# A graph network on one core: unread products and full rows in the first stage, and head scores placed beside the up product

**Profile.** How to read it: one execution, slowest core, us unless ns; L and a number is a source line. 1 busy time by engine, 2 the same in 40 slices (tenths; PEclk the granted TensorE clock), 3 DMA queues, 4 the chain that set the end, 5 groups by cost and what they waited for, 6 DMA issues and landing times.

```text
span 2041.6 us, 26937 instructions
## 1 busy us (share of the span) xinstructions
PE 1885.4 (92%) x8883; PEld 1500.9 (74%) x8961; DVE 1253.4 (61%) x3744; ACT 1031.9 (51%) x2542; POOL 830.0 (41%) x1003
## 2 busy tenths in 40 slices
PE   5777769999999999999999999999999999999996
PEld 3545447777777778777778777777777778888885
DVE  4234355556565777666574867566565877676666
ACT  3243335565565565565565565564565564344431
POOL 4101121344353543444353543443453534455454
PEclk7555559999999999999999999999999999999998
DMA  5000000000000000000000000100000000000001
GB/s 204 30 27 16 16 0 1 0 17 1 6 1 1 16 22 26 25 13 1 6 1 1 16 22 27 37 1 1 6 1 1 11 11 16 6 1 1 0 1 42
DMA packets 31017, 32.28 MB, mean 16 GB/s; under 512 B 1288, under 2 KB 29216, under 8 KB 30880
## 3 DMA queue, kind: packets, MB, share of 16 engines
q1 hardware_dynamic: 29328, 27.27, 4.0%
q10 hardware_dynamic: 1424, 3.28, 0.4%
q0 software_dynamic: 128, 0.02, 0.0%
HBM read 22.17 MB, written 8.39 MB: 15 GB/s over the span
## 4 chain that ended last, share of the span: by engine, by line
PE 71%; ACT 18%; issue 5%; DVE 4%; DMA 1%; POOL 0%; ACTq 0%; POOLq 0%; DVEq 0%
PE bank L846 24%; ACT w L547 7%; PE bank L773 7%; PE bank L689 7%; PE bank L691 6%; PE bank L690 6%; PE bank L810 4%; PE bank L761 3%; PE bank L749 2%; PE bank L730 2%; ACT w L573 2%; ACT L573 2%; PE bank L819 2%; ACT L590 2%; PE bank L737 1%
## 5 line engine op out<-in xcount | busy, mean ns | idle before, releaser
L846 PE MATMUL bank<-w,gelu 128*128 128x256 f32 x3072 | 736.6, 383 | 1.2 <-DVE xs L1141 1.0
L846 PEld LDWEIGHTS bank<-w,gelu 128*128 128x128 f32 x3072 | 565.1, 190 | 103.2 <-issue 30.2
L590 ACT ACTIVATE gelu<-bank,bias 128x512 f32<-128x512 f32 x384 | 266.1, 693 | 555.8 <-PE bank L691 555.1
L689 PE MATMUL bank<-nT_hi,w_hi 128*128 128x512 f32 x768 | 364.7, 475 | 13.2 <-ACT gelu L590 11.8
L691 PE MATMUL bank<-nT_hi,w_lo 128*128 128x512 f32 x768 | 303.6, 395 | 0.0
L690 PE MATMUL bank<-nT_lo,w_hi 128*128 128x512 f32 x768 | 303.5, 395 | 0.0
L404 POOL TENSOR_TENSOR xin<-xin,heads_out 128x256 f32<-128x256 f32 (+1 forms) x52 | 45.6, 876 | 533.0 <-DVE heads_out L1059 533.0
L396 POOL TENSOR_TENSOR rstd_n<-vareps_n,half_neg 128x4 f32<-128x4 f32 x96 | 97.4, 1014 | 341.9 <-DVE vareps_n L1072 341.9
L773 PEld LDWEIGHTS bank<-xh,hT 128*128 128x128 f32 x1024 | 153.9, 224 | 77.0 <-DVE hT L1049 42.3
L547 ACT ACTIVATE w<-w,top,edged 128x128 f32<-128x128 f32 x512 | 204.0, 485 | 0.0
L773 PE MATMUL bank<-xh,hT 128*128 128x34 f32 x1024 | 158.0, 305 | 44.8 <-DVE hT L1049 29.6
(11 more groups left out here) (115 smaller groups left out, 2556.8 us busy)
## 6 DMA issues: line engine op xcount, KB each, us to landing
xin<-in_x_dram SPq DMA_DIRECT2D x16, 512.0 KB, 4.4
out_dram<-xs SPq DMA_DIRECT2D x16, 512.0 KB, 2.8
adj_in<-in_adj_dram SPq DMA_DIRECT2D x16, 256.0 KB, 2.9
xs<-in_L_gnn_W_dram SPq DMA_DIRECT2D x6, 512.0 KB, 10.3
w<-in_L_gnn_W_dram SPq DMA_DIRECT2D x3, 1024.0 KB, 8.6
attw<-in_L_gnn_attn_w_dram ACTq DMA_DIRECT2D x1, 768.0 KB, 9.4
gamma<-in_L_gnn_g_dram ACTq DMA_DIRECT2D x2, 384.0 KB, 12.4
shift<-in_L_gnn_beta_dram ACTq DMA_DIRECT2D x2, 384.0 KB, 13.1
```

Of the source, the lines that this page charges most:

```text
L590: act.activation(gelu[:, e % RG, :], up_bank[f % 2][:, :], ACT.Gelu, bias=bias1[:, l * FT + f:l * FT + f + 1]).then_inc(s_g, 1)
L689: pe.matmul(dst, a_hi, b_hi, start=first, stop=False)
L846: mm = pe.matmul(half(down_bank[g], g), gelu[:, e % RG, c], w2[:, l, f, :], start=f == 0 and g % 2 == 0, stop=f == FT - 1 and g % 2 == 1)
```

**Old kernel.**

| what | value |
|---|---|
| median of three runs | 2040.41 us |
| time of the profiled execution | 2043.31 us |
| its span in the trace | 2041.6 us |
| TensorE matmul busy | 1885.4 us (92%) |
| VectorE, ScalarE, GpSimd busy | 1253.4, 1031.9, 830.0 us |
| mean granted TensorE clock | 0.933 of full |
| granted clock, 50 to 250 us | 0.50 to 0.53 |
| granted clock, 350 to 1950 us | 1.00 |

**Computes.**

```
# stage A, once: attention with H = 8 heads of 32 columns
xp     = x @ W_proj                               # per graph, split into 8 heads
scores = leaky_relu(a_src[i] + a_dst[j] + b_att)  # per head, 128 x 128
scores = where(adj > 0, scores, -1e30)
x      = layernorm(x + relu(softmax(scores) @ xh))
# stage B, L = 3 layers: attention with one head, then a feed-forward block
for l in range(3):
    scores = leaky(x @ attn_w[l, :d] + x @ attn_w[l, d:] + attn_b[l])   # 128 x 128, masked, self edges allowed
    h  = layernorm(x + softmax(scores) @ x) * g1 + beta1
    ff = gelu(h @ W1[l] + b1[l]) @ W2[l] + b2[l]                        # 256 -> 1024 -> 256
    x  = layernorm(h + ff) * g2 + beta2
out = layernorm(x_A + x)
```

**Patch.** In the first stage:
- `keep_warm` issues products of the identity with itself spread to 512 columns, into a PSUM bank whose content nobody reads: three per head, or one per head in slots that also have products for the biases, between the transposes of a head (`turn_head`) and its sum (`head_sum`).
- `weights_bias` is dealt out one column per head slot, where it stood in one block at a slot's end.
- The transposes of `x`, the projection and the rows of the next group come two or three head slots earlier, and the first two heads' scores of the next group are formed at the end of the slot before, no longer at the start of their own.
- The streams of ScalarE follow that order.

In both stages:
- The tiles `sel`, `rows0` and `rows1` have 128 rows where they had 40 and 36, all further rows zero.
- `edge0` and the identity that multiplies it are fp32r where they were bf16.
- The waste tile of `src_dst` has 4 slots of reuse with a wait, where it had 8.

In the steady slots a head's scores (`head_scores`) stand directly behind the up product, ahead of the sum of other heads and of the aggregation.

```
@@ -126,8 +126,9 @@
         prep_col = sb("prep_col", [P, 1])
         ident = sb("ident", [P, P])
         ident_b = sb("ident_b", [P, P], BF16)
+        ident_r = sb("ident_r", [P, P], F32R)
         off_diag = sb("off_diag", [P, P], BF16)
-        KR = 32 + H
+        KR = P
         sel = sb("sel", [KR, H], F32R)
         half_neg = sb("half_neg", [P, G])
 
@@ -135,7 +136,7 @@
         xin = sb("xin", [P, RX, G, D])
         xs = sb("xs", [P, RS, G, D])
         adj_in = sb("adj_in", [P, G, N], I32)
-        edge0 = sb("edge0", [P, RE0, G, N], BF16)
+        edge0 = sb("edge0", [P, RE0, G, N], F32R)
         edge1 = sb("edge1", [P, RE1, G, N], BF16)
         nT_hi, nT_lo = (sb(f"nT_{p}", [P, KD, NG], F32R) for p in ("hi", "lo"))
         gelu = sb("gelu", [P, RG, NG])
@@ -157,8 +158,8 @@
 
 
         sd = sb("sd", [P, 2, 2 * G])
-        sd_waste = sb("sd_waste", [P, 2 * G, D], BF16)
-        rows1 = sb("rows1", [32 + G, P], F32R)
+        sd_waste = sb("sd_waste", [P, 4, D], BF16)
+        rows1 = sb("rows1", [KR, P], F32R)
         w1 = sb("w1", [P, NG])
         pT = sb("pT", [P, NG])
         neg_max1 = sb("neg_max1", [P, G])
@@ -387,7 +388,7 @@
                 pool.wait_ge(s_edge0, k + 1)
                 if k >= RE1:
                     pool.wait_ge(s_z, rank[k - RE1, L - 1] + 1)
-                pool.tensor_tensor(edge1[:, k % RE1, :, :], edge0[:, k % RE0, :, :],
+                pool.tensor_tensor(edge1[:, k % RE1, :, :], f32(edge0[:, k % RE0, :, :]),
                                    spread(off_diag[:, :].rearrange("p (o n) -> p o n", o=1), [P, G, N]),
                                    ALU.mult).then_inc(s_edge1, 1)
 
@@ -598,6 +599,9 @@
                 for f in range(FT):
                     if k is not None:
                         head_exp(k, f // 2, f)
+                    if xk < TEAM and f == 5:
+                        head_rows(xk)
+                    if k is not None:
                         if f % 2 and f < FT - 1:
                             head_leaky(k, f + 1)
                             head_leaky(k, f + 2)
@@ -609,12 +613,13 @@
                         for part in range(KD):
                             nT_part(*after, part)
                     if xk < TEAM:
-                        if f in (3, 4):
-                            xT_part(xk, f - 3)
-                        if f >= 4:
-                            xh_part(xk, f - 4)
-                        if f == 5:
-                            head_rows(xk)
+
+                        if f == 1:
+                            xT_part(xk, 0)
+                        if f == 3:
+                            xT_part(xk, 1)
+                        if 3 <= f < 7:
+                            xh_part(xk, f - 3)
                     if f == 5 and later:
                         exponential(*later)
                 if after:
@@ -695,15 +700,20 @@
             nr = NB + 2 * NK
             pe.transpose(T[:, 0:nr], rows_in, ident[0:nr, 0:nr]).then_inc(s_cols_ps, 1)
 
-            def weights_bias(b):
+            def weights_bias(b, f):
                 l, k = blocks[b]
-                pe.wait_ge(s_cols, 1)
-                pe.wait_ge(s_stage[b % RS], 16 * (b // RS + 1))
+                if f == 0:
+                    pe.wait_ge(s_cols, 1)
+                    pe.wait_ge(s_stage[b % RS], 16 * (b // RS + 1))
                 c = NB + NK + l * KD + k
-                for f in range(FT):
-                    mm = pe.matmul(U1[:, k * NB + l * FT + f:k * NB + l * FT + f + 1],
-                                   stage(b)[:, f * P:(f + 1) * P], cols[:, c:c + 1], start=True, stop=True)
-                mm.then_inc(s_bmm, 1)
+                pe.matmul(U1[:, k * NB + l * FT + f:k * NB + l * FT + f + 1],
+                          stage(b)[:, f * P:(f + 1) * P], cols[:, c:c + 1], start=True, stop=True).then_inc(s_bmm, 1)
+
+            def keep_warm(bank_, n):
+
+                for _ in range(n):
+                    pe.matmul(bank_[:, :], ident_r[:, :],
+                              spread(ident_r[:, :].rearrange("p (o n) -> p o n", o=1), [P, G, P]), start=True, stop=True)
 
             def turn_x(k, part, turned):
 
@@ -744,7 +754,7 @@
                     pe.wait_ge(s_xb_free, 3 * k + 3)
                     pe.wait_ge(s_edge0, k + 1)
                 bank_ = score_bank(k, h)
-                pe.matmul(bank_[:, :], ident_b[:, :], edge0[:, k % RE0, :, :].rearrange("p g n -> p (g n)"),
+                pe.matmul(bank_[:, :], ident_r[:, :], edge0[:, k % RE0, :, :].rearrange("p g n -> p (g n)"),
                           start=True, stop=False)
                 pe.matmul(bank_[:, :], spread(sel[:, h:h + 1], [KR, P]), rows0[:, :], start=False, stop=True)\
                   .then_inc(s_hz, 1)
@@ -784,10 +794,9 @@
                 pe.wait_ge(s_edge1, k + 1)
                 pe.matmul(T[:, :], ident_b[:, :], edge1[:, k % RE1, :, :].rearrange("p g n -> p (g n)"),
                           start=True, stop=False)
-                K = 32 + G
                 for g in range(G):
                     c = slice(g * P, (g + 1) * P)
-                    mm = pe.matmul(T[:, c], spread(sel[0:K, g:g + 1], [K, P]), rows1[:, :],
+                    mm = pe.matmul(T[:, c], spread(sel[:, g:g + 1], [KR, P]), rows1[:, :],
                                    start=False, stop=g == G - 1)
                 mm.then_inc(s_z, 1)
 
@@ -849,18 +858,34 @@
 
             def first_slot(j):
                 k, xk, after, later = early_of(j, 1), either(j, 0, 0), unit(j + 1), unit(j + 2)
+                spare = T if j < -2 else U1
+                if k is None:
+                    for b in weight_blocks(j):
+                        for f in range(FT):
+                            weights_bias(b, f)
                 for f in range(FT):
                     if k is not None:
                         if f == 0:
-                            for h in range(4):
-                                wait(pe, s_hw, k * H + h - 1)
+                            for h in (2, 3):
+                                pe.wait_ge(s_hw, k * H + h - 1)
                                 head_scores(k, h)
+                            if j == -2:
+                                pe.wait_ge(s_bias, 1)
                         turn_head(k, f, 0)
+                        for b in weight_blocks(j):
+                            weights_bias(b, f)
+                        if not after or f < 6:
+                            keep_warm(spare, 1 if weight_blocks(j) else 3)
                         head_sum(k, f // 2, EARLY[f // 2], f % 2, (k + 1) * G)
+                        if xk < TEAM and f == 1:
+                            turn_x(xk, 0, 0)
                         if f in (1, 3):
                             for h in (f + 3, f + 4):
-                                wait(pe, s_hw, k * H + h - 1)
+                                pe.wait_ge(s_hw, k * H + h - 1)
                                 head_scores(k, h)
+                    elif f == 1:
+                        pe.wait_ge(s_wp_ready, 1)
+                        turn_x(xk, 0, 0)
                     if f == 0 and after:
                         pe.wait_ge(s_xb_free, 3 * TEAM)
                         aggregate(*after)
@@ -871,17 +896,19 @@
                     if after and f >= 5:
                         if f == 5:
                             pe.wait_ge(s_src, TEAM * G)
-                            pe.wait_ge(s_bias, 1)
                         up(*after, f - 5)
                     if xk < TEAM:
-                        if f in (3, 4):
-                            if xk == 0 and f == 3:
-                                pe.wait_ge(s_wp_ready, 1)
-                            turn_x(xk, f - 3, 0)
-                        if f >= 4:
-                            project(xk, f - 4, 0)
-                        if f == 5:
+                        if f == 2:
+                            turn_x(xk, 1, 0)
+                        if 2 <= f < 6:
+                            project(xk, f - 2, 0)
+                        if f == 4:
                             dst_rows(xk)
+                        if f == 7:
+
+                            for h in (0, 1):
+                                wait(pe, s_hw, xk * H + h - 1)
+                                head_scores(xk, h)
                     elif f == 7:
                         for part in range(2):
                             turn_x(xk, part, TEAM * H)
@@ -898,8 +925,6 @@
                         if after:
                             pe.wait_ge(s_nT_lo, rank[after] * KD + KD)
                         turn_probs(*later)
-                for b in weight_blocks(j):
-                    weights_bias(b)
 
             def slot(j):
                 now, after, later = unit(j), unit(j + 1), unit(j + 2)
@@ -913,21 +938,22 @@
                         up(*now, f + 3)
                     if after and f >= 5:
                         up(*after, f - 5)
-                    if done and f < len(done[2]):
```

(33 more changed lines are left out.)

3 lines of the change are left out of this document (1 added, 2 removed).

**After the run.** The kernel now needs 4.1% less time.

The changed kernel takes 1958.29 us (median of 4 runs, 1953.69 to 1959.86) against 2039.94 us for the kernel before on the same chip: a ratio of 0.9594, 95% interval 0.9576 to 0.9612, about 82 us less.

A forecast was written before the change was run, and what follows sets the result against it. TensorE was taken to bound the kernel. First stage: 103 us less, about 35 and perhaps 10 given back, some 5 gained, about 63 less; steady part some 9 less: 2040 - 63 - 9 = 1968 us, range 1930 to 2015.

The forecast's parts named there:

- the unread products (of the identity with itself, 58 in all) raise the clock for most of the first stage: First stage: 58 unread products make the array denser, so the clock rises for most of 40 to 305 us.
- 103 us for halved busy time: First stage, 40 to 305 us: 207 us of TensorE busy time would halve at full clock, 103 us less.
- 45 us given back: First stage: unread products and growing waits for ScalarE and VectorE give back about 35 us, a still falling clock perhaps 10.
- moving the projection and first scores earlier gives some 5 us: First stage: projection and first scores placed earlier were to save some 5 us.
- such a wait, of 2.16 us: First stage, one head: TensorE waits 2.16 us for ScalarE; waits for ScalarE were to grow as TensorE quickens.
- scores beside the up product save a change of type and the short rows, 0.1 us each, 9 us: Steady part: 64 to 96 heads' scores beside the up product, all in one type, take 0.1 us less each, some 9 us.
- the steady part is on the path, since TensorE is full: Steady part: TensorE is busy 97% at full clock, so the some 9 us saved there shorten the kernel.
- The way to a slower end: Clock stays low, unread products cost 16 us over 32 heads, earlier steady scores another 4: 2060 us; chance of slower 0.06.
- The forecast's 4 us for earlier scores in the steady slots: Steady slots, in the slower case: earlier scores wait for ScalarE another 4 us.

**Why the prediction was right in its total and wrong in its parts.**

The forecast was 1968 us, within a range of 1930 to 2015, from 63 us less in the first stage and 9 us less in the steady slots. Measured were 1958.29 us, with 53 and 31 us less in the traces. Two of its terms had the wrong cause or the wrong size, and the errors partly cancel.

**The main cause.** Two things make the measured gain, and runs of each alone show it. The new order of the first stage, put alone into the kernel before, took 1997.71 us, 45 us less. And with the row tiles alone put back from 128 to 40 and 36 rows the changed kernel took 2002.4 us, 44 us more. Of these 44 us, 33 lie in the steady slots and 11 in the first stage. Together that is 89 us, somewhat more than the 82 us of the whole: the order was added to a kernel with short rows, and the rows were shortened in a kernel with the new order.

**Step: the unread products (of the identity with itself, 58 in all) raise the clock for most of the first stage.** Wrong. Alone, added to the kernel before, they left it at 2042.25 us (ratio 1.0006, interval 0.9996 to 1.0015), with the stage's mean clock at 0.57 for 0.55. Taken out of the changed kernel they cost 5 us at the medians, 1963.45 us, with overlapping intervals, and the clock of the traced run stayed at 0.66 for 0.67. Two of its four runs were slower by about 10 us, so a few us of worth are not excluded. Nor did the clock hold at 2.4 GHz in the full change: 0.67 means 149 of 226 us at the low level, where the forecast had it up for most of the time. The forecast put down 103 us for halved busy time and 45 us given back, most of it by growing waits. Measured were 22 us less busy time and 31 us less idle time. That its sum for the stage came near 53 us is luck.

**Step: moving the projection and first scores earlier gives some 5 us.** Wrong: the order as a whole brought 45 us, and the dealing out of the bias products, one per head in place of a block, had no term at all. With the projection alone moved back the changed kernel took 1993.54 us, 35 us more; with the bias products alone put back into one block 1979.82 us, 22 us more; with the first two scores alone put back 1957.12 us, nothing. The reason for the first is a ring of waits: ScalarE's copy of a projection stood ahead of the next head's exp (the exponential of its scores), so TensorE waited for an exp that waited for TensorE. Those waits were 38.8 us in 18 places before and 15.8 us in 12 after, and 42.2 us in 19 with the projection moved back. The forecast named such a wait, of 2.16 us, as one for ScalarE that would grow, though ScalarE was busy only 16 to 21 of 50 us there. It did not ask what ScalarE was waiting for: just before that wait ScalarE stood idle for 1.16 us, until the product that its copy of the projection reads was done. The clock rose with the new order: with the order alone TensorE is busy 179 of 234 us of the stage for 201 of 279 us before, so 23 of 45 us are idle time and 22 us are the same products in less busy time, the clock at 0.62 for 0.55. The Trainium skill, in "TensorE: Matmul & The Clock Gate", Part 1, describes a gate that is throttled by default and released by activity. These runs show that moving the real work raised the clock and that the 58 added products by themselves hardly did. The busy share alone does not explain it: it was 72% of the stage at 0.55 before and 72% at 0.66 in the changed kernel without the unread products. What in the new spacing raises the level stays open.

**Step: scores beside the up product save a change of type and the short rows, 0.1 us each, 9 us.** The short rows were the right mechanism, mis-sized; place and type were not. The two score products of a head cost 0.28 us less (0.976 to 0.694 us), not 0.1, and the forecast left out the layers' score blocks, whose 36 rows also became 128: 46 blocks at 0.28 us, 13 us. With the order of the steady slots alone put back the kernel took 1957.18 us, and the stretch of steady slots was 1669.9 us against 1671.3. With the rows alone narrow again it was 1704.5 us against 1702.0 before, for all that the place and the fp32r edges were new. The forecast's 0.1 us is near the difference of the durations, 0.50 us for the 40-row product and 0.39 us for its neighbour; the cost is in the distance to its neighbours, 0.43 us to the next start where a full product of 512 columns has 0.23 us.

**Step: the steady part is on the path, since TensorE is full.** Right in kind: of some 40 us of shorter products 31 us reached the end, and the waits for gelu and for the copied head grew by 4.2 and 3.4 us.

**The way to a slower end**, an unmoved clock and unread products that cost 16 us, did not come. Where they were added alone the clock hardly moved, and they still cost nothing measurable: the waits for the copied head in which they stand fell from 29.6 to 10.8 us. The forecast's 4 us for earlier scores in the steady slots did not show either, as the two orders of those slots differ by 1.4 us over the whole stretch.

**What to carry to other kernels.**

When an engine waits for another that is mostly idle, ask what that one was waiting for: a copy placed one step behind its product, and a block of small products dealt out, were the parts that counted in an order worth 45 us here, and the clock rose with them. In a run of matmuls over 128 rows, try padding both operands of a 40-row product with zero rows, and cost a product by the distance of starts, not by its own duration. Measure unread products alone before counting on them.

**What the hardware showed that was not expected.**

At the full clock a product of 40 rows among products of 128 costs 0.28 us more than a full one, though it works on fewer values. The next start comes 0.32 us after the product ahead and 0.43 us after its own, where full products are 0.23 us apart: its weights are not loaded during the product ahead, nor the next ones during it. The Trainium skill, in "TensorE: Matmul & The Clock Gate", in its section "Why this matters for your kernels", gives the same time for a single product of 32 rows as for one of 128. The trace here differs for one of 40 rows among full ones, 0.49 against 0.40 us, and the measurement decides.

Added alone, fifty-eight unread products of 512 columns raised the mean clock of a 276 us stage by 0.02 only, while moving the real products alone raised it by 0.07 over 234 us without adding one.
